# Marks, small steps of the first norm and K's copy moved to VectorE, with a new order and new banks

### Which function is being tuned?

```python
def attn(x, Wq, Wk, Wv, Wo):          # NH, NKV, D = 16, 4, 64
    q = (x @ Wq.T).reshape(b, s, NH, D)
    k = (x @ Wk.T).reshape(b, s, NKV, D)
    v = (x @ Wv.T).reshape(b, s, NKV, D)
    k = jnp.repeat(k, n_rep, axis=2)
    v = jnp.repeat(v, n_rep, axis=2)
    scores = jnp.einsum('bqhd,bkhd->bhqk', q, k) * SCALE
    scores = SOFTCAP * jnp.tanh(scores / SOFTCAP)
    mask = (j <= i) & (j > i - WINDOW)
    scores = jnp.where(mask, scores, NEG)
    p = jax.nn.softmax(scores, axis=-1)
    o = jnp.einsum('bhqk,bkhd->bqhd', p, v).reshape(b, s, NH * D)
    return o @ Wo.T

def ffn(x, Wg, W1, b1, W2, b2):       # T = 4096 tokens, E = 8, C = T // E = 512
    logits = tokens @ Wg
    gates = jax.nn.softmax(logits, axis=-1)
    mask1 = jax.nn.one_hot(jnp.argmax(gates, axis=1), E)
    locations1 = jnp.cumsum(mask1, axis=0) - 1.0
    mask1 = mask1 * (locations1 < C)
    loc_s = jnp.sum(locations1 * mask1, axis=1).astype(jnp.int32)
    gates1 = jnp.sum(gates * mask1, axis=1)
    dispatch = mask1[:, :, None] * jax.nn.one_hot(loc_s, C)[:, None, :]
    combine = gates1[:, None, None] * dispatch
    expert_in = jnp.einsum('tec,th->ech', dispatch, tokens)
    hidden = jax.nn.relu(jnp.einsum('ech,ehf->ecf', expert_in, W1) + b1[:, None, :])
    expert_out = jnp.einsum('ecf,efh->ech', hidden, W2) + b2[:, None, :]
    return jnp.einsum('tec,ech->th', combine, expert_out)

mod = (_silu(c) @ wmod).reshape(4, 6, 1, -1)
sa, ca, ga, sb, cb, gb = (mod[:, i] for i in range(6))
ga, gb = (sign(g) * jnp.maximum(jnp.abs(g), 0.25) for g in (ga, gb))
h = _layernorm(x) * (1 + ca) + sa
x = x + ga * attn(h)
h = _layernorm(x) * (1 + cb) + sb
x = x + gb * ffn(h)
```

### Which lines change?

The 28 marks that GpSimd ran go to VectorE, where the last four already were, and each is written as nine columns (three groups of three, the source strided by four) instead of eight; the readers use the first eight. The variance and the negated mean of the first norm, which GpSimd wrote for two tiles at a time, become two operations on VectorE for each tile (vary1). K's copy out of PSUM goes from ScalarE to VectorE. All five engines get a new order in the lead-in, the loop and the tail, most PSUM uses get other banks, and two loads of x are issued at other points. The calls of run_between go from 15 with a total width of 37 to 16 with a total width of 32. The orders of ScalarE and VectorE, and most of those of TensorE and GpSimd, are cut here.

```diff
--- before.py
+++ after.py
@@ -49,35 +49,35 @@
     ("columns",): 4,
     ("idle",): 5,
     ("rows",): 2,
-    ("before", 0, 0): 0, ("before", 0, 1): 2, ("before", 1, 0): 1, ("before", 1, 1): 4,
-    ("count", 0): 0, ("count", 1): 4,
-    ("h2", 0): 2, ("h2", 1): 0,
-    ("k",): 1,
+    ("before", 0, 0): 0, ("before", 0, 1): 2, ("before", 1, 0): 0, ("before", 1, 1): 4,
+    ("count", 0): 3, ("count", 1): 3,
+    ("h2", 0): 2, ("h2", 1): 3,
+    ("k",): 5,
     ("logits", 0): 4, ("logits", 1): 2,
     ("pv", 0): 4, ("pv", 1): 4,
-    ("q", 0): 5, ("q", 1): 5, ("q", 2): 0, ("q", 3): 3,
+    ("q", 0): 5, ("q", 1): 3, ("q", 2): 0, ("q", 3): 2,
     ("sums", 0): 0, ("sums", 1): 0,
-    ("v",): 3,
+    ("v",): 1,
     ("wo",): 3,
...
-    ("before", 1, 0): 0, ("before", 3, 0): 0, ("before", LAST - 2, 1): 0, ("before", LAST - 1, 1): 1, ("before", LAST, 1): 2,
-    ("count", 1): 4, ("count", LAST - 4): 0,
-    ("h2", 3): 0, ("h2", LAST - 2): 4, ("h2", LAST): 1,
-    ("k", 1): 3,
-    ("logits", 2): 2, ("logits", LAST - 3): 3,
-    ("pv", LAST - 2): 3,
-    ("q", 0, 0): 3, ("q", 0, 3): 3, ("q", 1, 0): 2, ("q", 1, 1): 4, ("q", 1, 3): 3,
...
@@ -165,7 +165,8 @@
         logits, e8 = sb("logits", [P, TILES, 8]), sb("e8", [P, 8])
         top, top_at = sb("top", [P, TILES, 8]), sb("top_at", [P, TILES, 8], U32)
         neg_top, e_sum, gate = sb("neg_top", [P, TILES]), sb("e_sum", [P, TILES]), sb("gate", [P, TILES])
-        onehot = sb("onehot", [P, TILES, EXPERTS], BF16)
+        onehot_9 = sb("onehot", [P, TILES, EXPERTS + 1], BF16)
+        onehot = onehot_9[:, :, 0:EXPERTS]
         seen = sb("seen", [P, TILES + 1, EXPERTS], BF16)
         prod8 = sb("prod8", [P, EXPERTS])
         slot = sb("slot", [P, TILES])
@@ -179,7 +180,7 @@
         ones_b = sb("ones_b", [P, P], BF16)
         ones32 = sb("ones32", [P, 32])
         neg_half = sb("neg_half", [P, 2])
-        iota8i, iota8 = sb("iota8i", [P, EXPERTS], I32), sb("iota8", [P, EXPERTS])
+        iota8i, iota_9i, iota_9 = sb("iota8i", [P, EXPERTS], I32), sb("iota_9i", [P, 12], I32), sb("iota_9", [P, 3, 4])
         tok_id = sb("tok_id", [P, TILES], I32)
         empty_row = sb("empty_row", [P, ROW])
 
@@ -272,7 +273,7 @@
             (WoH[:, REP:, :], WoL[:, REP:, :], stage_o[:, REP:, :]), (WoH[:, :REP, :], WoL[:, :REP, :], stage_o[:, :REP, :]))
         SPLIT_K, SPLIT_Q0, SPLIT_V, SPLIT_Q1, SPLIT_O1, SPLIT_O0 = range(6)
         split_in = (wk_in, wq0_in, wv_in, wq1_in, wo_in, wo_in)
-        CONSTS, MASKS = 15, 18
+        CONSTS, MASKS = 16, 19
 
         turn_banks = [own[:, n, :] for n in (0, 1)]
         up_banks = [turns[:, n, :] for n in (0, 1, 2, 3)]
@@ -338,13 +339,15 @@
                     sp.wait_ge(scored, e + 1)
                     clear_rows(e - 1)
                 if e // 2 == EXPERTS // 2:
+                    sp.wait_ge(pv_done, 2)
+                    load_x(2)
                     sp.wait_ge(pv_done, 3)
                     clear_rows(EXPERTS - 2)
                     sp.wait_ge(pv_done, 4)
                     clear_rows(EXPERTS - 1)
-                if EXPERTS // 2 < e // 2 <= EXPERTS // 2 + 2:
+                if e // 2 == EXPERTS // 2 + 2:
                     sp.wait_ge(pv_done, e // 2)
-                    load_x(e // 2 - EXPERTS // 2 + 1)
+                    load_x(3)
                 if is_tile(e - 13) and e - 13 <= LAST - 4:
                     store_x(e - 13)
                 if is_tile(e - 12) and e - 12 <= LAST - 4:
@@ -647,174 +650,198 @@
             pe.matmul(ps[0:BATCHES, 0:3 * P], siluT[:, :], stage_m[:, 3 * P:6 * P], start=True, stop=True).then_inc(rows_done, 1)
             freed[n] = mod_kept, 1
             run_idle(1, 1)
+            project_q(0, 1)
+            project_q(0, 3)
             project_q(0, 0)
-            project_q(0, 1)
+            turn_x(1)
             project_k(0)
+            project_v(0)
             project_q(0, 2)
...
             correct(2)
             score(4, 0)
-
-            for e in range(-6, TILES - 14, 2):
-                if is_tile(e + 6):
-                    out_project(e // 2 + 3)
+            out_project(0)
+            project_q(3, 0)
+            turn_y(0)
+            score(4, 1)
+            attend(3)
+            correct(3)
+            score(5, 0)
+            turn_y(1)
+            project_q(3, 1)
+
+            for e in range(-8, TILES - 18, 2):
+                if is_tile(e + 14):
+                    project_k(e // 2 + 7)
+                    project_v(e // 2 + 7)
+                if is_tile(e + 16):
+                    project_q(e // 2 + 8, 2)
+                if is_tile(e + 7):
+                    score_experts(e + 7)
+                if is_tile(e + 2):
+                    count(e + 2)
+                if is_tile(e + 13):
+                    score(e + 13, 1)
+                if is_tile(e + 3):
+                    count(e + 3)
+                if is_tile(e + 16):
+                    project_q(e // 2 + 8, 3)
+                if is_tile(e + 18):
+                    turn_x(e // 2 + 9)
                 if is_tile(e + 12):
-                    project_q(e // 2 + 6, 0)
-                if is_tile(e + 4):
-                    score_experts(e + 4)
-                if is_tile(e + 6):
-                    turn_y(e + 6)
+                    attend(e + 12)
+                    correct(e + 12)
+                if is_tile(e + 14):
+                    score(e + 14, 0)
+                if is_tile(e + 8):
+                    turn_h2(e + 8)
                 if is_tile(e + 10):
-                    score(e + 10, 1)
+                    out_project(e // 2 + 5)
+                if is_tile(e + 16):
+                    project_q(e // 2 + 8, 0)
+                if is_tile(e + 8):
+                    score_experts(e + 8)
+                if is_tile(e + 10):
+                    turn_y(e + 10)
+                if is_tile(e + 14):
+                    score(e + 14, 1)
+                if is_tile(e + 13):
+                    attend(e + 13)
                 if is_tile(e + 9):
-                    attend(e + 9)
-                    correct(e + 9)
+                    turn_h2(e + 9)
                 if is_tile(e + 11):
-                    score(e + 11, 0)
-                if is_tile(e + 5):
-                    turn_h2(e + 5)
-                if is_tile(e + 12):
-                    project_v(e // 2 + 6)
-                    project_q(e // 2 + 6, 1)
-                if is_tile(e + 7):
-                    turn_y(e + 7)
-                if is_tile(e):
-                    count(e)
-                if is_tile(e + 1):
-                    count(e + 1)
-                if is_tile(e + 12):
-                    project_k(e // 2 + 6)
-                if is_tile(e + 14):
-                    project_q(e // 2 + 7, 2)
-                if is_tile(e + 5):
-                    score_experts(e + 5)
-                if is_tile(e + 11):
-                    score(e + 11, 1)
...
             turn_y(LAST - 2)
             pe.wait_ge(tanhed, 2 * TILES)
-            run_between(4)
-            turn_h2(LAST - 4)
-            run_between(2)
-            count(LAST - 8)
-            run_between(3)
-            count(LAST - 7)
+            run_between(1)
             score_experts(LAST - 4)
-            run_between(2)
             count(LAST - 6)
-            out_project(BLOCKS - 1)
             run_between(1)
             count(LAST - 5)
             turn_h2(LAST - 3)
+            run_between(2)
+            score_experts(LAST - 3)
+            run_between(4)
+            run_between(1)
+            count(LAST - 4)
+            run_between(3)
+            out_project(BLOCKS - 1)
+            run_between(1)
+            count(LAST - 3)
+            run_between(2)
+            turn_h2(LAST - 2)
             turn_y(LAST - 1)
+            turn_y(LAST)
             run_between(1)
-            score_experts(LAST - 3)
-            count(LAST - 4)
-            turn_y(LAST)
-            turn_h2(LAST - 2)
-            run_between(2)
             score_experts(LAST - 2)
             run_between(4)
             run_between(2)
-            count(LAST - 3)
+            count(LAST - 2)
             run_between(4)
-            run_between(1)
-            count(LAST - 2)
             turn_h2(LAST - 1)
             run_between(2)
+            turn_h2(LAST)
             score_experts(LAST - 1)
-            run_between(4)
-            run_between(3)
-            count(LAST - 1)
-            turn_h2(LAST)
             run_between(2)
             score_experts(LAST)
+            run_between(1)
+            count(LAST - 1)
+            run_between(1)
+            count(LAST)
 
             def place(t, e):
                 pe.wait_ge(h2_done, t + 1)
@@ -829,7 +856,6 @@
                 last.then_inc(rows_turned, 1)
 
             place(LAST - 2, 0)
-            count(LAST)
             place(LAST - 1, 0)
             place(LAST, 0)
             place(LAST - 2, 1)
...
@@ -970,12 +996,6 @@
```

(222 more changed lines are left out.)

870 lines of the change are left out of this document (398 added, 472 removed).

### What did one profiled run look like?

The page is one execution under the profiler, slowest core; times in us unless marked ns, Lnnn a source line. Parts: engine busy times, 40 slices in busy tenths (PEclk is TensorE's granted clock), DMA queues, the critical chain, the costliest instruction groups (busy, mean ns, idle before and its releaser), DMA issues.

```text
span 427.0 us, 20697 instructions
## 1 busy us (share of the span) xinstructions
PE 411.3 (96%) x8460; PEld 340.8 (80%) x8460; DVE 269.7 (63%) x972; ACT 303.9 (71%) x553; POOL 312.2 (73%) x451
## 2 busy tenths in 40 slices
PE   8999999999999999999999999999999999999992
PEld 4878888988888888778888888898877674889991
DVE  6657465646566666576666665665747876486751
ACT  4898677787878787878787888797765633655540
POOL 4466547768688988889898887888897983176663
PEclk9999999999999999999999999999999999999998
DMA  8356221200001010102020201010111173794110
GB/s 255 118 193 223 79 78 52 79 10 10 9 11 47 9 60 22 60 23 71 11 72 13 68 29 54 28 52 29 59 41 36 42 246 107 247 368 156 33 45 29
DMA packets 29718, 33.85 MB, mean 79 GB/s; under 512 B 2882, under 2 KB 26951, under 8 KB 29624
## 3 DMA queue, kind: packets, MB, share of 16 engines
q1 hardware_dynamic: 26120, 23.76, 17.4%
q0 software_dynamic: 3072, 8.37, 5.5%
q10 hardware_dynamic: 432, 0.40, 0.3%
HBM read 15.69 MB, written 16.91 MB: 76 GB/s over the span
## 4 chain that ended last, share of the span: by engine, by line
PE 86%; POOL 4%; issue 3%; DVE 2%; ACT 2%; DMA 2%; POOLq 0%; SPq 0%; ACTq 0%; DVEq 0%
PE own L483 8%; PE turns L409 7%; PE turns L411 6%; PE turns L885 6%; PE turns L410 6%; PE own L488 6%; PE turns L534 5%; PE turns L567 5%; PE turns L558 5%; PE turns L523 3%; PE turns L496 3%; PE turns L583 3%; PE turns L588 3%; PE turns L584 3%; PE turns L540 3%
## 5 line engine op out<-in xcount | busy, mean ns | idle before, releaser
L2064 POOL TENSOR_TENSOR PM<-PR,visible 128x512 f32<-128x512 f32 x64 | 82.9, 1298 | 16.4 <-ACT PR L1003 16.1
L2073 POOL TENSOR_TENSOR OL<-O,OH 128x512 fp32r<-128x512 f32 x60 | 76.6, 1289 | 8.0 <-ACT OH L1010 7.8
L997 ACT ACTIVATE PR<-own 128x1024 f32<-128x1024 f32 x64 | 65.3, 1021 | 12.8 <-DVE own L1360 12.4
L1003 ACT ACTIVATE PR<-PR 128x1024 f32<-128x1024 f32 x64 | 67.1, 1055 | 0.4
L1360 DVE COPY_PREDICATED own<-before,turns 128x512 f32<-128x512 uint32 x56 | 38.8, 693 | 27.9 <-PE turns L496 27.5
L983 ACT ACTIVATE Q<-turns 128x512 f32<-128x512 f32 x64 | 37.8, 594 | 20.8 <-PE turns L496 14.4
L1386 DVE STREAM_TRANSPOSE sumsT<-turns 128x512 f32<-128x512 f32 x32 | 22.9, 716 | 43.9 <-PE turns L540 43.9
L2122 POOL DMA_INDIRECT sorted_rows<-PAY,slot_i x32 | 34.5, 1079 | 18.1 <-issue 11.0
L483 PE MATMUL own<-Q,K 64*32 64x256 f32 x1024 | 44.0, 383 | 2.8 <-ACT PR L997 2.4
L1010 ACT ACTIVATE OH<-O 128x512 fp32r<-128x512 f32 x64 | 38.6, 622 | 8.1 <-DVE O L1410 6.1
L1410 DVE TENSOR_TENSOR O<-turns,R 128x512 f32<-128x512 f32 x64 | 42.1, 681 | 2.9 <-PE turns L567 1.7
(11 more groups left out here) (217 smaller groups left out, 1142.9 us busy)
## 6 DMA issues: line engine op xcount, KB each, us to landing
sorted_rows<-empty_row SPq DMA_DIRECT2D x8, 776.0 KB, 4.6
out_dram<-PAY SPq DMA_DIRECT2D x32, 64.0 KB, 2.0
w_stage<-w_dram SPq DMA_DIRECT2D x16, 128.0 KB, 3.0
PR<-sorted_rows SPq DMA_DIRECT2D x2, 776.0 KB, 8.6
x_sb<-sorted_rows SPq DMA_DIRECT2D x2, 776.0 KB, 11.8
x_sb<-x_dram SPq DMA_DIRECT2D x3, 512.0 KB, 4.4
O<-w_dram SPq DMA_DIRECT2D x4, 256.0 KB, 5.1
Q<-sorted_rows SPq DMA_DIRECT2D x1, 776.0 KB, 5.4
```

The source lines that it names most:

```text
L997: act.activation(pr, own[:, :, :].rearrange("p a n -> p (a n)"), ACT.Tanh, scale=SCORE_SCALE).then_inc(tanhed, 1)
L1003: act.activation(pr, pr, ACT.Exp, scale=SOFTCAP).then_inc(exped, 1)
L2064: pool.tensor_tensor(PM[:, u % P_RING, NEAR_KEPT].rearrange("p (r n) -> p r n", n=HALF), PR[:, u % P_RING, NEAR].rearrange("p (r n) -> p r ...
L2073: pool.tensor_tensor(OL[:, t % 2, :, half], O[:, t % 2, :, half], OH[:, t % 2, :, half].bitcast(F32), ALU.subtract).then_inc(ol_done, 1)
```

### How long did it take before?

| | us |
|---|---|
| median of 3 runs | 428.09 |
| lowest, highest | 427.62, 428.82 |
| the profiled execution, its own time | 428.76 |
| the profiled execution, its span | 427.0 |
| TensorE busy | 411.3 (96% of the span) |
| GpSimd busy | 312.2 (73%) |
| ScalarE busy | 303.9 (71%) |
| VectorE busy | 269.7 (63%) |
| mean granted TensorE clock | 0.996 |

### Faster or slower?

Slower: a run takes 1.7% more time than it did.

The changed kernel takes 436.05 us (median of 9 executions, 433.11 to 437.28) against 428.13 us before (median of 10): the ratio of the means is 1.017, with a 95% interval of 1.0141 to 1.0199. By the medians it is 7.9 us slower. The executions spread over 4 us where the old kernel's spread over 2.5, and the profiled execution, which is not among the nine, was quicker than all of them: its own time is 431.36 us and its span 429.5 us, so that trace shows only 2.5 us of the loss. Two more profiles of the same kernel, taken beside its variants, have spans of 432.1 and 432.6 us and show more.

What follows compares the result with a forecast made beforehand. The prediction took TensorE to bound the kernel and summed gains of 1.3 us (idle), 0.5 us (marks) and 1.1 us (zero matmuls) to 2.9 us, so 425.2 us, with a range from 421.8 to 429.3 us.

Steps and rivals of the forecast that it cites:

- TensorE bounds the kernel, so other engines count only through its 3.9 us of idle time: From 30 to 330 us TensorE is busy 296.1 of 300; other engines count only through its idle and the end.
- the 1.3 us that the forecast took back: Less loaded GpSimd and ScalarE hand masks and exps over sooner, regaining about 1.3 of TensorE's 3.9 us of idle.
- VectorE can hold the added 26 us: VectorE, busy 191 of 300 us, has room for marks (6.4 us), K's copy (10.9) and norm steps (9.0).
- The way to the slower side: VectorE's added work delays merges and scales: 0.25 us for each of 16 pairs, 4 us, about 429.5 us; slower 0.21.
- The zero matmuls, minus five widths for 1.1 us: At the end, zero matmuls filling TensorE's waits shrink by five widths, 0.22 us each on the chain: 1.1 us gained.
- 0.5 us for the marks: In the last tiles the chain waits for GpSimd; marks gone from that engine gain an estimated 0.5 us.

Runs made afterwards that it cites:

- a slower trace: Third trace of the changed kernel, nothing altered, timed beside its variants: 435.7 us against 428.19 us for the kernel before, ratio 1.0192.
- the moves alone: The kernel before, old orders and banks, with only the marks, the first norm's small steps and K's copy put on VectorE: 433.2 us, ratio 1.0116.

### Why was the prediction wrong?

The forecast was 425.2 us, with 421.8 to 429.3; the kernel took 436.05, 7.9 us more than before, and outside the range.

Times inside the kernel are told here by the start of the low part of the output projection of a block of two tiles. In the kernel before, block 7 (tiles 14 and 15) comes at 194.62 us and block 13 at 316.99. Two causes were found: a wait for a scatter, worth 2.3 us in the same rounds and up to 3.8 us where it was taken out alone, and the lead-in, worth 3.3 us. With both taken out, 5.6 of 7.5 us are gone. The first is called the main one because its steps can be followed in every trace; by the medians the two are of like size.

**The main cause, a wait for a scatter.** The indirect DMA that scatters a tile's rows reads them out of a ring of eight payload slots, and the residual add of the tile eight on writes that slot again. The new order issues the scatter of each odd tile some 6 us later, while that add stays where it was. In the old kernel the scatter of tile 7 begins at 195.77 us and the add of tile 15 at 204.78, with no wait; in the changed one 201.65 and 205.64, with a wait of 1.37 us. The timelines of GpSimd and VectorE (start, duration, line, what, idle before and its releaser), first of the kernel before:

```profile
195.77 1.10 POOL L2122 DMA_INDIRECT sorted_rows<-PAY,slot_i  x1 [0.41 <-issue]
...
204.78 0.28 DVE L1418 TENSOR_TENSOR PAY<-turns,x_sb 128x128 f32<-128x128 f32 x1
```

and of the changed one:

```profile
201.65 1.01 POOL L2185 DMA_INDIRECT sorted_rows<-PAY,slot_i  x1 [1.82 <-issue]
...
205.64 0.29 DVE L1445 TENSOR_TENSOR PAY<-turns,x_sb 128x128 f32<-128x128 f32 x1 [1.37 <-issue]
```

The distance fell from 9.0 to 4.0 us. A scatter needs nearly as long: the six of these whose landing the same trace tells landed 3.1 to 3.7 us after their start, and each time the add began 0.08 us after the landing. In a slower trace it was 4.66 us from the scatter to the add. The other DMA that reads the slot, the store of the residual sum, had landed more than 50 us before. The changed kernel has 8 such waits in each of three traces, 7.5 to 9.0 us in total. With ten payload slots instead of eight, and the same order, these waits are gone, and the stretch between block 7 and block 13 takes 123.5 us instead of 125.8 to 127.5 (122.4 before). With the lead-in mended, this edit alone moved the median from 432.37 to 430.11 us in the same rounds; on the changed kernel as it is, the ratio to the kernel before fell from 1.0192 (other rounds) to 1.0093.

The late add holds the PSUM bank that the next routing matmul (L610, the scores of the experts) needs, and delays K's copy behind it, for which the score matmuls (L486) wait. TensorE's waits between block 7 and block 13 in the first trace, of which the kernel with ten slots has neither:

```profile
PE own L486 <- DVE K L1389: 0.5, 2, 0.3
PE turns L610 <- DVE PAY L1445: 0.5, 1, 0.5
```

That is 1.0 us written as idle, where the stretch is 2.3 us longer than with ten slots; the rest isn't written as idle. Which of the two ways costs more wasn't tried apart. With the add moved behind 2.3 us of other work on VectorE, its waits for the scatter were gone too, but the bank came free late in pair after pair and the kernel took 442.43 us.

The Trainium skill ("DMA: Bandwidth & Descriptors", "Anatomy of one DMA — SWDGE (gpsimd) path") says that most of a DMA's fixed time lies in the receipt of the last write, behind the issuing instruction. The traces agree in kind: the issuing instruction ends after 1.0 us, and the median from issue to landing in the changed kernel is 3.0 us.

**The second cause, the lead-in.** The change put eight small steps of the first norm between the full and the low part of the first block of x on VectorE. The low part began at 10.20 us instead of 9.17, and the first projection at 10.76 instead of 9.74. Of this 1.0 us, 0.3 come from ahead of these steps: TensorE's first transpose of x already began at 7.58 us instead of 7.28. The timelines of VectorE and TensorE, of the kernel before:

```profile
9.17 0.42 DVE L1352 TENSOR_TENSOR XL<-turns,XH 128x256 fp32r<-128x256 f32 x1
...
9.74 0.55 PE L409 MATMUL turns<-XH,WqH 128*128 128x256 f32 x1
```

and of the changed one:

```profile
10.20 0.41 DVE L1373 TENSOR_TENSOR XL<-turns,XH 128x256 fp32r<-128x256 f32 x1
...
10.76 0.55 PE L412 MATMUL turns<-XH,WqH 128*128 128x256 f32 x1 [0.42 <-DVE XL L1373]
```

With the low part put back directly behind the full one and a load of x issued one tile later, the kernel took 432.37 us, against 435.7 for the changed kernel in the same rounds. That the two edits together gave some 3.3 us is shown; what made up so much of it is open. In the trace with the low part put back, the first projection follows the transpose after 2.60 us instead of 3.18 (2.46 before), which is 0.6 us. TensorE stops once for 1.35 us in three of five traces with the load where the change had put it and in neither of the two with the late one; that may be another part. The one trace of each shows 1.3 us at block 0, but traces of one and the same lead-in lie up to 3.7 us apart there. The two edits weren't tried apart, and whether fewer of the later waits came with them isn't shown.

**What TensorE's busy time hides.** TensorE from block 7 to block 13, first of the kernel before, then of the changed one (window, its length, then TensorE's busy time and number of matmuls, and the same for the other engines):

```profile
194.62:316.99 122.37, 121.53 (x3030) 103.28 (x3029) 78.60 (x306) 97.86 (x182) 103.84 (x148) 1.00 0.14 43
194.55:320.37 125.82, 124.22 (x3031) 101.52 (x3030) 80.73 (x330) 95.56 (x181) 99.42 (x132) 1.00 0.13 42
```

The same matmuls take 3.45 us longer, and the busy time rises by 2.69 of it: only 0.76 us is written as idle. The Trainium skill ("Perfetto Trace Analysis", "Summary: the profiler window per engine type") says that TensorE's window ends at an estimated end. These rows agree with that.

**Step by step.**

- "TensorE bounds the kernel, so other engines count only through its 3.9 us of idle time" is the step that failed. TensorE's idle time in the 300 us from 30 to 330 did fall, by 1.1 us (3.9 to 2.7), close to the 1.3 us that the forecast took back, and the kernel got slower. Matmuls overlap in the record (each of the projection's is drawn 0.28 us long and the next starts 0.12 us later), so a stop of up to 0.16 us leaves no gap and a longer one leaves only its remainder. The old trace shows this too: its 32 matmuls of one step are spaced 0.027 us and drawn 0.38 us long. In the slower trace one wait for the bank is written as 0.60 us, where the routing matmul starts 0.88 us after the start of the matmul before it. Between block 7 and block 13 the 3.45 us of loss show as 0.76 us of idle time. Idle time that goes needn't give time back either: from block 0 to block 7 it fell from 1.39 to 0.39 us and the stretch took 142.69 us against 142.73. So the term of 1.3 us in the forecast's sum gained nothing.
- "VectorE can hold the added 26 us" was right in size. The marks took 6.8 us for 32, K's copies 10.9, the norm's steps 8.6, by the rows, though overlapping, so that the engine's busy time rose by only 11.6 us. With the moves alone in the old order, the seven pairs between block 0 and block 7 took 142.96 us against 142.73. Yet that kernel took 433.2 us in all, ratio 1.0116 (1.0085 to 1.0147), with K's copy late once by 1.1 us and one stop of 1.7 us of open cause. With both causes mended the changed kernel carries all the added work and is 1.9 us over the kernel before, so where these steps stand counts for more than that VectorE runs them.
- The way to the slower side was named as VectorE's added work ahead of merges and scales, 0.25 us in each of 16 pairs, so 4 us and 429.5 us (425.2 and 4 are 429.2, and the stated range ended at 429.3). The direction was right and the size half of the 7.9 us. The mechanism wasn't: in none of the three traces of the changed kernel does TensorE's list of waits name a merge or a scale, and the wait that was found isn't work of VectorE at all, but its order standing still for a transfer.
- The zero matmuls, minus five widths for 1.1 us, and 0.5 us for the marks: from block 13 to the end the changed kernel takes 108.7 to 109.1 us against 110.0, a gain of 0.9 to 1.3 us instead of 1.6. That isn't shown to be the zero matmuls' doing: with the moves alone, the old order and all 37 widths it takes 109.4 us, 0.6 less than before, and with ten slots and 32 widths 109.5. These are one trace each, and no kernel changed the zero matmuls alone.
- With both causes taken out the kernel is at 430.11 us, ratio 1.0045 (1.0024 to 1.0065): the moves with the new order gain nothing on the old kernel. In that trace 1.1 us are lost between block 7 and block 13. Measured from start to start of its matmuls, attend (the sums and the product with V) takes 22.0 us of that stretch in each of the seven traces with the new loop of TensorE and 20.7 to 20.8 in both with the old one, so the new order of TensorE itself has a cost. What makes it wasn't tried.

### What carries over to other kernels?

A ring of buffers that a DMA empties is a hidden edge between two engines' orders: before reordering, take the distance from each scatter to the write that reuses its slot, and compare it with the landing time, not with the duration of the issuing row. An engine that executes in order passes such a wait on to all that stands behind it and to every bank it holds, so the engine with 35% idle time can still set the pace. And a busy share of 96 to 99% on an engine whose records overlap is no proof that it doesn't wait: compare the start of the same step in both traces, and in more than one trace where executions spread.

### What did the runs show of the hardware?

- The pace of TensorE doubles during the lead-in in all traces, but the clock row shows it only in some. In the first trace of the changed kernel the granted clock is 0.50 (1.2 of 2.4 GHz) from 8 to 14 us, after TensorE had stood 1.96 us before its first transpose; in the kernel before it is written as 1.00, and yet its projection matmuls start 0.21 us apart until 13.7 us and 0.12 us apart after it, as they do at 0.50 and 1.00 in the other. The clock column of the first microseconds can't be trusted there; the spacing of matmuls can.
- In three traces with the early load of x TensorE stopped once for 1.35 us in the middle of a run of matmuls that wait for nothing, between 45 and 49 us, and "issue" is written before it. Two other traces of the same lead-in don't have it, nor the two with the load issued later. Its cause is open.
- A mark of nine columns took 212 ns on VectorE, and one of eight took 230 ns there and 335 ns on GpSimd in the old kernel.
